# Half of the second FFN's first batch moved into and behind the last scan pair

### What is the reference?

```python
# x: (4, 512, 128); E = 8 experts, F = 512; a second layer norm and FFN like the first end the block
x = x + 0.5 * ffn(layernorm(x))
x = x + attn(layernorm(x))          # two layers of a selective scan, see `pairs` below
x = x + 0.5 * ffn(layernorm(x))

def ffn(xt):                        # 2048 tokens
    logits = xt @ Wr + br
    gates = entmax_bisect(logits)   # over 8 experts
    gates = where(gates > 1e-9, gates, 0)
    h = relu(einsum('td,edf->etf', xt, W1) + b1)
    y = einsum('etf,efd->etd', h, W2) + b2
    return einsum('etd,te->td', y, gates)
```

### What does the change do?

- W1 of experts 0 to 3 is loaded in the pair before the last, W2 of experts 0 to 3 and W1 of experts 4 to 7 in the last one; W2 of experts 4 to 7 between the spreads of the gates in FFN 2.
- Batches 0 and 1 get `x` added and are normalised one pair earlier; batch 2 as late as before.
- In the last pair TensorE computes the logits of batches 0 and 1 at step 3 and hidden slices 0 to 11 at steps 3 and 5 to 15, ScalarE their ReLU; slices 12 to 15 and the output products of experts 0 to 3 follow behind the last step. The hidden slices are kept in 16 buffers, the four outputs in four PSUM banks.
- VectorE gates batches 0 and 1 together (8 tiles of 128 tokens) behind the last reduction, ahead of the last pair's `gated_output`.
- FFN 2 begins with slice 16, gates batches 2 and 3 together, and splits the weights on ScalarE and GpSimd from its start on.

```diff
 # scan block, SP
+ if c == 4 and i + 2 == PAIRS:
+     sp.wait_ge(s_yg, i * ET)
+     sp.dma_start(xb[2], dram["x_scratch"][:, 0:2, :]).then_inc(s_xd[0], 16)
+     sp.wait_ge(s_in, PAIRS * ET)
+     sp.dma_start(sh.w[:, 0, 0:4 * FT, :], dram["w1"][:, 0:4 * FT, :]).then_inc(sh.s_w2[0], 16)
+ if c == 5 and i + 1 == PAIRS:
+     sp.wait_ge(s_da, (2 * PAIRS) * ET * NS)
+     sp.dma_start(sh.w[:, 1, 0:4 * FT, :], dram["w2"][:, 0:4 * FT, :]).then_inc(sh.s_w2[1], 16)
+     sp.dma_start(sh.w[:, 0, 4 * FT:S1, :], dram["w1"][:, 4 * FT:S1, :]).then_inc(sh.s_w2[2], 16)
+ for c in range(2):
+     sp.wait_ge(sh.s_gtc, c + 1)
+     sp.dma_start(dram["g_scratch"][c, :, :], sh.gts[:, c, :]).then_inc(sh.s_gst, 16)
 # scan block, TensorE
+ def early_hidden(q):
+     ...
+     pe.matmul(early_bank(q), sh.w[:, 0, q, :], xn[:, 0, :], start=True, stop=True).then_inc(sh.s_mm1, 1)
+ def early_expert(e):
+     ...
+     for f in range(FT):
+         q = e * FT + f
+         pe.wait_ge(sh.s_act, q + 1)
+         pe.matmul(ps[:, early_y[e], :], sh.w[:, 1, q, :], early[q], start=(f == 0), stop=(f == FT - 1)).then_inc(sh.s_mm2, 1)
...
-     if not more and k in (11, 12):
-         second_mean(k - 11)
-     if not more and k in (14, 15):
-         second_variance(k - 14)
+     if more and not further and k in (12, 14):
+         second_mean(k // 2 - 6)
+     if more and not further and k == 15:
+         second_variance(0)
+     if not more and k == 1:
+         second_variance(1)
+     if not more and k == 3:
+         first_logits()
+         early_hidden(0)
+     if not more and k >= 5:
+         early_hidden(k - 4)
...
  second_mean(2)
+ early_hidden(12)
+ early_hidden(13)
+ early_expert(0)
  second_variance(2)
+ early_hidden(14)
+ early_hidden(15)
+ early_expert(1)
+ early_expert(2)
+ first_gate_transposes(0)
+ first_gate_transposes(1)
+ early_expert(3)
  out_product(PAIRS - 1)
 # scan block, VectorE, behind the last step
- for k in (UN - 2, UN - 1):
-     reduce_states(PAIRS - 1, k)
- second_normalise(1)
+ reduce_states(PAIRS - 1, UN - 2)
  second_centre(2)
+ reduce_states(PAIRS - 1, UN - 1)
+ gating_begins()
+ for k in range(GATE_STEPS + 1):
+     gating_round(k)
+     if k == 2:
+         second_normalise(2)
+ gating_ends()
  for et in range(ET):
      gated_output(PAIRS - 1, et)
- second_normalise(2)
  residual(PAIRS - 1)
  add_x(NB - 1)
 # FFN 2
  def hidden_bank(q):
-     return q % 3 if q < S1 else q % 4
+     return (q % 3 if first_ffn else (5, 2)[q % 2]) if q < S1 else q % 4
  def y_bank(ge):
-     return (4, 5, 3)[ge % 3] if ge < E else 4 + ge % 2
+     if ge >= E:
+         return 4 + ge % 2
+     return (4, 5, 3)[ge % 3] if first_ffn else (4, 3, 0, 1, 4, 3, 4, 5)[ge]
...
+ centre(3)
+ split_high(1)
+ split_low(1)
+ combine(0)
+ normalise(3)
+ combine(1)
+ split_high(2)
+ combine(2)
+ split_low(2)
+ combine(3)
+ entmax(2 * TT, G, ps_logits23, 2, beside_last_batches)
```

More of the change, by code:

```diff
@@ L41 @@
 HR = 3
+EARLY = 16
+GATE_STEPS = 6
 GA = 4
@@ L84, in __init__ @@
         self.norm_w = sb("norm_w", [128, NL])
+        self.gts = sb("gates_by_expert", [E, 2, L])
+        self.xs = sb("xs", [128, NB * TT, E])
+        self.z = sb("z", [128, NB * TT, E])
+        self.zz = sb("zz", [128, 2, NB * TT, E])
+        self.gates = sb("gates", [128, NB * TT, E])
+        self.mx = sb("mx", [128, NB * TT])
+        self.sums = sb("sums", [128, 2, NB * TT])
+        self.tau = sb("tau", [128, NB * TT])
+        self.inv = sb("inv", [128, NB * TT])
+        self.step = sb("step", [128, NB * TT])
         area = self.w[:, :, :, :].rearrange("p m s d -> p (m s d)")
@@ L116, in __init__ @@
         self.s_out = sem("x_stored")
-        self.s_w2 = [sem(f"second_w{k}_loaded") for k in ("1_0", "2_0", "_1", "_2_3", "_4_to_7")]
+        self.s_w2 = [sem(f"second_w{k}_loaded") for k in ("1_0_to_3", "2_0_to_3", "1_4_to_7", "2_4", "2_5", "2_6", "2_7")]
+        self.s_mm1 = sem("second_hidden_product_ready")
+        self.s_act = sem("second_hidden_by_scalar_ready")
+        self.s_mm2 = sem("second_hidden_used")
+        self.s_log = sem("second_logits_ready")
+        self.s_xs = sem("second_logits_read")
+        self.s_gates = sem("second_gates_ready")
+        self.s_gt = sem("second_gates_transposed")
+        self.s_gtc = sem("second_gates_copied")
+        self.s_gst = sem("second_gates_stored")
         self.s_pre = sem("scan_weights_loaded")
@@ L181, in build @@
             xc = gb[1]
-            gts = sb("gates_by_expert", [E, 2, L])
             prod = sb("prod", [D, 2, L])
[L184 to L192, removed]
+            gts, xs, z, zz, gates, mx, sums, tau, inv, step = sh.gts, sh.xs, sh.z, sh.zz, sh.gates, sh.mx, sh.sums, sh.tau, sh.inv, sh.step
             s_x = [sem(f"x{c}_loaded") for c in range(NB)] if self.src is not None else None
@@ L278, in wait_y_bank @@
                     eng.wait_ge(s_prod, last[-1] + 1)
+                if not first_ffn and ge == E - 1:
+                    eng.wait_ge(s_act, S1 - 1)
             with nc.Block() as block:
@@ L303, in _ @@
                             load_w(1, e)
[L304 to L306 removed]
                     def spread_gates(c):
[L309 to L311 removed]
+                        if not first_ffn and c == 1:
+                            sp.wait_ge(s_xn, 1)
+                        if first_ffn or c > 1:
+                            sp.wait_ge(s_gtc, c + 1)
+                            sp.dma_start(dram["g_scratch"][c, :, :], gts[:, c % 2, :]).then_inc(s_gst, 16)
+                        sp.wait_ge(s_gst, 16 * (c + 1 if first_ffn else max(c + 1, 2)))
                         for e in range(E):
@@ L316, in spread_gates @@
                               .then_inc(s_gb[c % 2][min(e, 2)], 16)
+                            if not first_ffn and c == 0 and 2 <= e < 6:
+                                load_w(1, e + 2)
                     def store_x(c):
@@ L388, in hidden_product @@
                                 wait_weights(pe, 0, s // FT)
-                            if s == 2:
+                            if s == 2 and first_ffn:
                                 pe.wait_ge(s_xs, 1)
@@ L410, in expert_product @@
                                 wait_weights(pe, 1, e)
-                                if e == 1:
+                                if e == 1 and first_ffn:
                                     wait_normed(pe, 3)
                             elif c == 1:
-                                pe.wait_ge(s_wl, 2 * e + 2)
+                                pe.wait_ge(s_wl, split_order.index((e, 1)) + 1)
                         wait_low(pe, q)
@@ L429, in _ @@
                         pe.wait_ge(s_c, 16 * 4)
-                    logits(ps_logit0, 0, TT)
-                    for q in range(QS + LAG):
+                        logits(ps_logit0, 0, TT)
+                    else:
+                        mean(3)
+                    for q in range(q0, QS + LAG):
                         if q < QS:
@@ L435, in _ @@
                             variance(1)
-                        if q == 1:
+                        if first_ffn and q == 1:
                             mean(3)
@@ L439, in _ @@
                             variance(2)
-                        if q == 4:
+                        if q == (4 if first_ffn else 17):
                             variance(3)
-                        if q == 8:
-                            if first_ffn:
-                                pe.wait_ge(s_ident, 32)
+                        if first_ffn and q == 8:
+                            pe.wait_ge(s_ident, 32)
                             gate_transposes(0)
@@ L447, in _ @@
                             logits(ps_logits, TT, G)
+                        if not first_ffn and q == 20:
+                            logits(ps_logits23, 2 * TT, G)
                         for c in range(1, NB):
-                            if q == c * S1 - 4:
+                            if q == c * S1 - 4 and (first_ffn or c > 1):
                                 gate_transposes(c)
-                        if q >= LAG:
+                        if q >= q0 + LAG:
                             expert_product(q - LAG)
@@ L550, in _ @@
                             rstd(2)
-                        if q == 4:
+                        if q == (4 if first_ffn else 18):
                             rstd(3)
-                        if q == 8:
+                        if first_ffn and q == 8:
                             copy_gates(0)
-                        if 10 <= q < 10 + 2 * E:
+                        if first_ffn and 10 <= q < 10 + 2 * E:
                             split_high((q - 10) // 2, (q - 10) % 2)
+                        if not first_ffn and q < EARLY + 4:
+                            split_high(q - EARLY, 0)
+                            split_high(q - EARLY, 1)
+                        elif not first_ffn and q < EARLY + 12:
+                            split_high(4 + (q - EARLY) % 4, (q - EARLY) // 4 - 1)
                         for c in range(1, NB):
```

(140 more changed lines are left out.)

95 lines of the change are left out of this document (55 added, 40 removed).

### What does the profiler show before the change?

How to read it: one execution, slowest core, us unless ns; L and a number is a source line. 1 busy time by engine, 2 the same in 40 slices (tenths; PEclk the granted TensorE clock), 3 DMA queues, 4 the chain that set the end, 5 groups by cost and what they waited for, 6 DMA issues and landing times. The chain is left out here.

```text
span 993.5 us, 11187 instructions
## 1 busy us (share of the span) xinstructions
PE 936.4 (94%) x3088; PEld 524.6 (53%) x3088; DVE 729.6 (73%) x972; ACT 765.7 (77%) x1625; POOL 630.6 (63%) x580
## 2 busy tenths in 40 slices
PE   7999999987899999999899998999889599999998
PEld 3447777763344455444444543535334244688886
DVE  4715555554578999999999999999889765345454
ACT  5467888867988887997979979888652247699996
POOL 0073444531577889889898898989889306344443
PEclk9999999998879979899898999998779799999999
DMA  6201041102011122212111112112224130202020
GB/s 218 86 25 61 28 151 39 68 15 79 27 59 45 62 66 73 76 45 85 66 64 65 65 64 65 64 64 76 76 85 164 35 119 1 86 1 96 26 82 12
DMA packets 28126, 66.61 MB, mean 67 GB/s; under 512 B 4928, under 2 KB 5184, under 8 KB 27936
## 3 DMA queue, kind: packets, MB, share of 16 engines
q1 hardware_dynamic: 28064, 65.89, 19.5%
HBM read 63.39 MB, written 2.49 MB: 66 GB/s over the span
## 5 line engine op out<-in xcount | busy, mean ns | idle before, releaser
L1521 DVE TENSOR_TENSOR_SCAN h<-decay,ps_m 128x1024 f32<-128x1024 f32 x128 | 292.5, 2285 | 16.0 <-PE ps_m L1011 9.7
L1011 PE MATMUL ps_m<-g,su 80*128 80x512 f32 x512 | 269.7, 652 | 23.3 <-DVE h L1521 9.6
L1344 POOL TENSOR_TENSOR hc_for_vector<-h,cb 128x1024 f32<-128x1024 f32 x96 | 228.4, 2379 | 14.1 <-DVE u L1436 6.0
L574 POOL TENSOR_TENSOR hidden_low_f<-hidden_f,hidden_high_f 128x512 fp32r<-128x512 f32 x96 | 124.0, 1291 | 159.2 <-ACT hidden_f L523 159.2
L1196 ACT ACTIVATE decay<-w,aneg 128x256 f32<-128x256 f32 x512 | 213.2, 495 | 2.8 <-DVE w L1427 1.8
L1011 PEld LDWEIGHTS ps_m<-g,su 80*128 80x128 f32 x512 | 98.2, 203 | 153.1 <-issue 127.5
L696 DVE TENSOR_TENSOR hidden_low_f<-ps_f,hidden_high_f 128x512 fp32r<-128x512 f32 x96 | 66.4, 691 | 123.1 <-ACT ps_f L520 117.6
L1311 POOL TENSOR_TENSOR g<-xn 64x512 f32<-64x512 f32 (+1 forms) x128 | 109.1, 854 | 31.5 <-DVE xn L1480 23.8
L568 POOL TENSOR_TENSOR w_low_f<-w,w_high_f 128x512 fp32r<-128x512 f32 x32 | 39.5, 1304 | 93.0 <-DVE gates_f L661 93.0
L1344 POOL TENSOR_TENSOR hc_for_pe<-h,cb 128x1024 f32<-128x1024 f32 x32 | 75.4, 2355 | 14.8 <-PE ps_m L1023 8.0
L522 ACT ACTIVATE hidden_high_f<-ps_f,b 128x512 fp32r<-128x512 f32 x96 | 66.4, 692 | 22.2 <-PE ps_f L401 14.5
(11 more groups left out here) (207 smaller groups left out, 1662.2 us busy)
## 6 DMA issues: line engine op xcount, KB each, us to landing
cb<-c_scratch SPq DMA_DIRECT2D x64, 512.0 KB, 3.6
gates_spread_f<-g_scratch SPq DMA_DIRECT2D x64, 256.0 KB, 4.8
w<-in_w SPq DMA_DIRECT2D x32, 256.0 KB, 5.7
x_res<-in_x SPq DMA_DIRECT2D x4, 256.0 KB, 3.7
x_scratch<-x_res SPq DMA_DIRECT2D x4, 256.0 KB, 4.4
w<-in_conv_w SPq DMA_DIRECT2D x1, 1024.0 KB, 8.4
out_x<-a SPq DMA_DIRECT2D x4, 256.0 KB, 4.3
w<-in_w_in SPq DMA_DIRECT2D x1, 674.0 KB, 9.3
```

The costliest lines, as they stand in the source:

```text
L574: pool.tensor_tensor(hl[:, q % RING, :], hf[:, q % RING, :], hh[:, q % RING, :].bitcast(F32), ALU.subtract)\
L1011: mm = pe.matmul(ps[:, 2 * et + b, :], su[c % 2][:, et * 128:(et + 1) * 128], g[c % 2][:, b * NS // 2:(b + 1) * NS // 2, :], start=True, s ...
L1344: pool.tensor_tensor(out, h[un % HR][:, :, :], cb[:, q % CBR, :, :], ALU.mult).then_inc(s_hc, 1)
L1521: dve.tensor_tensor_scan(h[un % HR][:, :, :].rearrange("p n t -> p (n t)"), decay[:, half, et, ch, :, :].rearrange("p n t -> p (n t)"), ps ...
```

### What were the times without the change?

| what | value |
|---|---|
| time of the profiled execution | 995.32 us |
| span of the trace | 993.5 us |
| busy: PE, DVE, ACT, POOL | 936.4, 729.6, 765.7, 630.6 us |
| last scan of the last pair | 776.27 to 778.56 us |
| last work of the scan block (`add_x`, batch 3) | 791.77 to 792.46 us |
| FFN 2, first product; first split product of batch 1 | 793.0 us; 853.1 us |
| granted TensorE clock, 700 to 780 us, in tens of us | 0.92, 0.50, 0.84, 0.54, 1.00, 1.00, 1.00, 1.00 |
| DVE busy in the same slices, of 10 us | 9.90, 7.87, 8.01, 8.73, 9.72, 9.90, 9.93, 9.93 |

### What did the forecast say?

TensorE was taken to bound the time behind the last scan pair; -30 (work leaving FFN 2) + 12.5 (gating) + 2 (fourth expert) + 2.5 (spreading gates) = -13 us, giving 987 us, between 977 and 998.

### Faster or slower?

New time over old: 0.9837, so faster.

The changed kernel takes 988.93 us (median of 5 runs, 982.13 to 989.16) where the kernel before takes 1004.05 us (5 runs, 996.9 to 1006.27): ratio 0.9837, 95% interval 0.9801 to 0.9873. The profiled execution took 982.13 us against 995.32 us before, 13.2 us less.

The account below looks back on a forecast made before the run.

Parts of the forecast that it names:

- main mechanism: FFN 2, batch 0: TensorE's back-to-back stretch loses 16 hidden and 16 output products, 27.5 us; only this stretch gets shorter.
- 30 us less: FFN 2, batch 0: 32 products at 0.86 us, 27.5 us, plus logits and gate transposes, some 3 us, leave the stretch.
- 2.5 us of waits for the spread gates: Start of FFN 2: spreading the gates before the fifth expert can free a bank costs 2 to 3 us more.
- The gating delays the residual: Behind the last pair: joint gating ahead of the last gated output delays the block-ending residual, 12.5 us with one normalisation.
- while VectorE ends the pair: End of last pair: products beyond the twelve hidden ones run on TensorE while VectorE finishes; no separate cost given.
- 2 us for the fourth expert: Behind the gate transposes on TensorE: the fourth expert's output products hold the out product back by another 2 us.
- the 14.5 us: Behind the last scan, up to FFN 2: added delay from gating with one normalisation, 12.5 us, and fourth expert, 2 us.
- The other side: Last pair: at half clock, twelve products and logits stretch pair and tail 20 us, kernel about 1007 us; slower over 1%: 0.10.
- 2 us a step free: Last pair: VectorE's scans set the pace, so TensorE at full clock has about 2 us free per step for twelve products.

### Why was the prediction right?

I forecast 987 us and a gain of 13 us, because half of batch 0's products would leave FFN 2 at a price of about 14 us behind the last pair. The median is 988.93 us, and the two profiled executions differ by 13.2 us. Direction, size and main mechanism held; two parts of the account did not.

**The main cause.** FFN 2's first batch is a stretch in which TensorE runs product behind product at 0.86 us. With 32 of its 64 products, the logits of batches 0 and 1 and the first gate transposes done earlier, it shrank from 60.10 to 32.97 us, 27.1 us less (in a second trace of the kernel before it took 63.47 us). I had counted 30 us less and 2.5 us of waits for the spread gates at the new start, 27.5. The waits that came at the start were others: TensorE stood 1.6 us for the normalisation of batch 3 and a ReLU, and with its granted clock at 0.54 behind them four products took 3.1 us longer; it did not wait for the gates. So this sum came out for a partly different reason. These products went to places where TensorE had been waiting. Behind the last scan it had been busy in 7.47 of 16.73 us; after the change it is busy in 23.85 of 27.97 us. So 20 products of 17.2 us, put there, lengthened that stretch by only 11.2 us. The other twelve run under the scans of the last pair. With these twelve and their ReLU put behind the pair instead, and the work the same, the stretch was 39.47 us and the kernel took 999.67 us, 0.9969 of the time before instead of 0.9837: most of the gain was gone.

**"The gating delays the residual" was half of the truth.** The gating is about as long as forecast: a round of eight tiles takes 1.58 us (1.55 assumed), and it put the gated output 11.3 us later relative to the last scan (12.5 forecast). But I let the rest of TensorE's work run "while VectorE ends the pair" at no price but 2 us for the fourth expert. This step failed: TensorE's queue is a second chain beside the gating, and as long. The gates were ready at 798.60 us, and TensorE, busy without a gap, came to their transposes at 798.66 us. With six of the seven rounds left out the gated output came 10.2 us earlier and FFN 2 not at all: 27.91 instead of 27.97 us behind the last scan. With 12 of the 16 output products left out instead it was 26.85 us. With both left out it was 17.61 us. So whoever shortens one of the two alone gains next to nothing. From the transposes on there is one chain again: the fourth expert, the out product, the residual. The fourth expert did hold the out product back, which began 4.45 us behind the gated output instead of 3.05, so by 1.4 us; but the out product itself took 1.88 us, at a granted clock of 1.00, instead of 3.34 us at 0.59. The two cancel, and so the 14.5 us that I had for this stretch became the 11.2 measured.

**"Batches 0 and 1 one pair earlier" was not free.** I gave no price to what moves into the pair before the last. It grew from 63.02 us (63.13 in a second trace of the kernel before) to 70.27 us, while the last pair went only from 62.76 to 61.82. VectorE sets this pair: it was busy in 69.44 of the 70.27 us, waits inside its instructions included. The two additions of `x` that moved in took 4.70 and 2.57 us instead of 0.68, because VectorE had to wait in them for GpSimd. With them left out the pair took 65.44 us. These waits are not all of it: in two other traces the first addition took only 1.05 us, and the pair still 67.96 and 69.55 us. What the rest of the growth is was not tested; three more operations of VectorE moved in with the additions, about 0.6 us each. By stages, from the start of that pair: +7.25 - 0.94 + 11.24 - 27.12 = -9.6 us.

**What made up the rest.** In the profiled execution the pair before the last started 3.6 us earlier than before, though the work ahead of it is the same; -9.6 - 3.6 = -13.2. This start lay between 646.9 and 660.5 us in eight traces (mean granted clock up to there 0.95 in the four that started by 650.5 us, 0.93 to 0.94 in the others), and FFN 2 of the kernel before took 200.5 us in one trace and 203.9 in the other; against that other trace the stages above add up to -14.6 instead of -9.6 us. So part of the agreement to a few us is luck: I missed +6 us in the pairs, had 3 us too much behind them, and the run gave 3.6 us back. Both profiled executions are also faster than the medians, which lie 15.1 us apart. What the earlier blocks contribute to the ratio of 0.9837 beyond the stages above stays open.

**The other side did not come.** I named half clock in the last pair, with the pair and its tail 20 us longer. The clock did dip, to 0.74 on average between 740 and 760 us, and VectorE waited 6.7 us for TensorE there. But before the change the pair had dips too (0.50 and 0.54), and its length fell by 0.9 us. That TensorE has 2 us a step free there held in part: against the trace with the twelve products behind the pair (55.96 us) their 10.3 us cost the pair 0.9 us in a trace at clock 1.00 and 5.9 us in one at 0.92.

### What carries over to other kernels?

Work on the engine that sets a stage can be moved to where that engine waits, but price the place it goes to on every engine: what bounds it, and what else the move takes along. Where two engines end a stage together, cutting either alone shows next to nothing; cut both before calling one of them harmless. When several terms delay one point, ask first whether they add up in one queue or run side by side.

### What did the hardware show that I had not expected?

**An addition of two tiles in SBUF waits for GpSimd.** The first two additions of `x` on DVE in the changed kernel, then POOL around them:

```profile
685.91 4.70 DVE L1617 TENSOR_TENSOR a<-a,xb 128x512 f32<-128x512 f32 x1
...
694.64 2.57 DVE L1617 TENSOR_TENSOR a<-a,xb 128x512 f32<-128x512 f32 x1
```

```profile
685.24 1.06 POOL L1467 TENSOR_TENSOR g<-xn 64x512 f32<-64x512 f32 x1
686.26 0.23 POOL L1528 TENSOR_TENSOR carry_in<-w,h 128x16 f32<-128x16 f32 x1
686.45 1.28 POOL L1472 TENSOR_TENSOR u<-w,x_res 128x512 f32<-128x512 f32 x1
687.68 2.38 POOL L1500 TENSOR_TENSOR hc_for_vector<-h,cb 128x1024 f32<-128x1024 f32 x1
690.01 1.07 POOL L1467 TENSOR_TENSOR g<-xn 64x256 f32<-64x256 f32 x1
...
694.30 2.37 POOL L1500 TENSOR_TENSOR hc_for_vector<-h,cb 128x1024 f32<-128x1024 f32 x1 [0.97 <-DVE w L1592]
696.62 1.50 POOL L1467 TENSOR_TENSOR g<-xn 64x512 f32<-64x512 f32 x1
```

The first addition ends at 690.61 us, 0.55 us behind the end of the fourth POOL row (690.06): it sat through the rest of the first and the next three GpSimd instructions, which followed each other almost without a gap. (In two other traces of kernels with the same additions the first took 1.05 us and the second 2.60 and 2.59: the wait depends on where the addition falls.) The second ends 0.54 us behind the multiplication that ran from 694.30 to 696.67 us. GpSimd paid too: the instruction behind each addition's wait, at 690.01 and at 696.62 us, took 1.07 and 1.50 us, where the same ones take 0.61 and 1.06 us elsewhere in this trace. The Trainium skill, SBUF — State Buffer, section "Who interferes with whom", says that a VectorE instruction with two SBUF inputs contends with a GpSimd instruction that reads SBUF, and that this is an exclusive lock: whichever comes later is blocked. The trace agrees (4.70 us for 0.68 us of work), and shows that the addition can lose several times in a row. With one input in SBUF and the other in PSUM there was no such wait. The same kind of instruction on tiles of the same size, in the middle of a GpSimd multiplication, DVE and then POOL:

```profile
783.39 0.68 DVE L1621 TENSOR_TENSOR xn<-a,banks 128x512 f32<-128x512 f32 x1
```

```profile
782.49 2.38 POOL L1500 TENSOR_TENSOR hc_for_vector<-h,cb 128x1024 f32<-128x1024 f32 x1 [1.12 <-DVE u L1592]
```

In the kernel without the additions the reduction that stands in their place, which has one SBUF input but only 8 columns, took 0.15 us beside a GpSimd multiplication as well.

**Filling TensorE's waits also paid in clock.** The out product before, behind waits of TensorE of 4.27 and 2.90 us:

```profile
787.60 3.34 PE L1042 MATMUL ps_m<-sz,w_out 128*128 128x512 f32 x4 [0.17 <-DVE sz L1452]
```

Behind the last scan the granted clock was 0.69 on average before and 0.94 after; while the out product ran it was 0.59 before, mostly half clock (1.2 GHz), and 1.00 after (2.4 GHz), where it took 1.88 us. With 12 of the 16 output products left out and the gating kept, TensorE idled for 7.29 us; behind the gap the clock was 0.50, and the eight gate transposes took 1.87 us instead of 1.04.
